# Reordering routing, table loads and the last layer's tail in a four-layer conditioned kernel

**Profile.** How to read it: one execution, slowest core, us unless ns; L and a number is a source line. 1 busy time by engine, 2 the same in 40 slices (tenths; PEclk the granted TensorE clock), 3 DMA queues, 4 the chain that set the end, 5 groups by cost and what they waited for, 6 DMA issues and landing times.

```text
span 141.1 us, 3239 instructions
## 1 busy us (share of the span) xinstructions
PE 118.1 (84%) x1083; PEld 91.1 (65%) x1083; DVE 89.0 (63%) x344; ACT 69.2 (49%) x154; POOL 74.7 (53%) x111
## 2 busy tenths in 40 slices
PE   4899769999899979688589679999999989969910
PEld 4777659898887424244133479899999879946600
DVE  2460736879779986487840188888788855133591
ACT  3008970769886787875300055655655650015500
POOL 3009572929680886748760007587887875000480
PEclk9999999999999999999986999999999999999995
DMA  2999999999920271011114997101110101640013
GB/s 42 318 405 397 347 407 396 409 409 318 207 51 8 34 128 57 0 57 38 57 38 41 142 126 186 44 37 42 56 42 37 60 37 56 184 118 0 0 37 112
DMA packets 23506, 19.33 MB, mean 137 GB/s; under 512 B 11378, under 2 KB 20627, under 8 KB 23491
## 3 DMA queue, kind: packets, MB, share of 16 engines
q1 hardware_dynamic: 17122, 15.13, 37.8%
q0 software_dynamic: 1248, 2.57, 5.1%
q10 hardware_dynamic: 5120, 1.43, 4.5%
HBM read 12.99 MB, written 4.63 MB: 125 GB/s over the span
## 4 chain that ended last, share of the span: by engine, by line
DVE 29%; PE 21%; POOL 19%; issue 13%; DMA 13%; DVEq 1%; ACT 1%; SPq 1%; ACTq 0%; POOLq 0%
PE bank L658 20%; DVE sb_tX L1308 6%; DVE sb_hlo L1313 5%; POOL sb_tX L381 5%; POOL paged L401 4%; POOL sb_rstd L340 4%; DMA sb_gb<-returned 4%; DMA sb_x_tok<-in_x 3%; DMA sb_page_room<-paged 3%; DVE sb_stats L1094 2%; POOL sb_x_tok L365 2%; DMA paged<-sb_rows,sb_slots 2%; DMA returned<-sb_w,sb_page_ends 2%; DVE sb_rows L1166 1%; DVE sb_mv L1097 1%
## 5 line engine op out<-in xcount | busy, mean ns | idle before, releaser
L451 POOL DMA_INDIRECT returned<-sb_w,sb_page_ends x23 | 26.1, 1135 | 19.1 <-ACT sb_w L615 13.6
L609 ACT ACTIVATE sb_hhi<-sb_tX 128x512 f16<-128x512 f32 x23 | 14.5, 631 | 24.5 <-DVE sb_tX L1308 24.5
L1308 DVE SCALAR_TENSOR_TENSOR sb_tX<-bank,sb_side 128x512 f32<-128x512 f32 x23 | 15.9, 692 | 11.3 <-PE bank L658 10.8
L340 POOL TENSOR_TENSOR sb_rstd<-sb_veps,sb_minus_half 128x2 f32<-128x2 f32 x16 | 11.4, 713 | 20.0 <-DVE sb_veps L1101 19.8
L658 PE MATMUL bank<-sb_w_high,sb_hhi 128*128 x92 | 16.8, 221 | 3.0 <-DVE sb_hlo L1313 3.0
L658 PE MATMUL bank<-sb_page_room,sb_w_high 128*128 128x128 f16 x184 | 17.8, 220 | 1.2 <-DMA sb_page_room<-paged 1.0
L658 PE MATMUL bank<-sb_wraw,sb_ident_split 128*128 128x512 f32 x32 | 16.7, 604 | 0.7 <-ACT sb_w_low L572 0.7
L658 PE MATMUL bank<-sb_w_low,sb_hhi 128*128 x92 | 16.6, 220 | 0.0
L658 PE MATMUL bank<-sb_w_high,sb_hlo 128*128 x92 | 16.6, 220 | 0.0
L658 PE MATMUL bank<-sb_page_room,sb_w_low 128*128 128x128 f16 x92 | 16.6, 220 | 0.0
L1313 DVE SCALAR_TENSOR_TENSOR sb_hlo<-sb_tX,sb_hhi 128x512 f16<-128x512 f32 x23 | 15.7, 682 | 0.1
(11 more groups left out here) (192 smaller groups left out, 265.0 us busy)
## 6 DMA issues: line engine op xcount, KB each, us to landing
sb_w<-in_layer_weights SPq DMA_DIRECT2D x8, 514.0 KB, 6.1
sb_wraw<-in_expert_weights SPq DMA_DIRECT2D x8, 512.0 KB, 10.3
sb_gb<-in_layer_rows SPq DMA_DIRECT2D x8, 192.0 KB, 6.6
paged<-sb_page_room SPq DMA_DIRECT2D x1, 1495.0 KB, 19.2
sb_x_tok<-in_x SPq DMA_DIRECT2D x4, 128.0 KB, 4.6
sb_gb<-returned SPq DMA_DIRECT2D x4, 128.0 KB, 3.0
sb_gb<-returned ACTq DMA_DIRECT2D x4, 128.0 KB, 5.0
out<-sb_f SPq DMA_DIRECT2D x4, 128.0 KB, 1.9
```

The lines of the kernel that those rows point to most:

```text
L340: g.tensor_tensor(rstd[:, which, two], veps[:, which, two], minus_half[:, :], ALU.pow).then_inc(S(f"rstd{which}"), 1)
L451: g.indirect_dma_start(returned, bass.IndirectOffsetOnAxis(ap=page_ends[:, j, 0:1], axis=0), yrow[:, j, :], None).then_inc(S("returned"), 16)
L609: a.activation(hhi[:, j % DEEP, :, :], hid[:, j % DEEP, :, :], ACT.Relu).then_inc(S("hhi"), 1)
L1308: done(v.scalar_tensor_tensor(hid[:, j % DEEP, :, :], up_ps[j % DEEP][:, :].rearrange("p (c n) -> p c n", c=C), 1.0 / SPLIT, bias.unsqueez ...
```

**Starting point.**

| what | value |
|---|---|
| median of 3 runs | 143.37 us (142.6 to 143.44) |
| the profiled execution's own time | 143.21 us |
| its span | 141.1 us |
| granted TensorE clock, mean | 0.978 of full |
| TensorE busy | 118.1 us (84%) |
| VectorE busy | 89.0 us (63%) |
| GpSimd busy | 74.7 us (53%) |
| ScalarE busy | 69.2 us (49%) |
| chain that ended last, largest shares | VectorE 29%, TensorE 21%, GpSimd 19%, issue 13%, DMA 13% |

**Reference program.**

```python
# layer 0: an expert MLP per batch, GELU, residual, layer norm
h = gelu(x @ Wi[idx0] + bi[idx0]);  r = h @ Wo[idx0] + bo[idx0] + x
f = layernorm(r) * gamma[idx0] + beta[idx0]
# layer 1: stencils along both axes (the mixed term is a gradient along both)
df = -(grad_x(A0*f) + grad_y(A1*f)) + 0.5*(grad2_x(B0*f) + grad2_y(B1*f)
     + grad_x(grad_y(B2*f)) + grad_y(grad_x(B2*f)))
x1 = maximum(f + df*dt, 0)
# layer 2: norm per token, norm over tokens, style from a subject, 8 experts, top 2
h = layernorm(x1) * ln_g + ln_b
h = (h - h.mean(tokens)) * rsqrt(h.var(tokens) + 1e-8)
gamma, beta = split(style_mlp(subj_emb[idx2]))
h = h * (softplus(gamma) + 1e-8) + beta
gates, idx = top_k(softmax(h @ router), 2);  gates /= gates.sum()
y = sum over the 2 chosen e of gate_e * (relu(h @ w1[e] + b1[e]) @ w2[e] + b2[e])
x2 = x1 + y
# layer 3: an adapter per batch, residual, layer norm
h = gelu(x2 @ down_W.T + down_b)
h = (h @ expert_W[idx3].T + expert_b[idx3]  if idx3 is valid else h) + domain_emb[idx3]
out = layernorm(h @ up_W.T + up_b + x2) * ln_gamma + ln_beta
```

**Change tried.** It has these parts. (1) ScalarE runs `softplus()` and the GELU table load after it behind the GELUs and the mixed term of stage one, not before them. (2) VectorE takes pair 2's moments ahead of pair 1's slots; GpSimd takes pair 2's root and affine ahead of pair 1's first scatter. (3) Pair 3's style affine is done on VectorE, between pair 2's choice and the rest of pair 2's routing, not on GpSimd. (4) ScalarE takes pair 2's style and high rows before later weight splits, and TensorE's weight products are split around pair 2's logits and places accordingly. (5) ScalarE loads the ends of pages 0 to 2 before the page loop and the rest behind the first page's relu. (6) `returned` comes in five loads, not eight: batches 0, 2-3 and 6-7 on the SP queue, 1 and 4-5 on the ACT queue. (7) The tail's turns, downs and ups are in a new order on TensorE and ScalarE, and the sums of TensorE that are done again later are one set, not three.

```diff
...
         block = ctx.enter_context(nc.Block())
-        def load_returned(queue, b):
-            queue.dma_start(yk[:, b, :, :], returned[2 * b * P:2 * (b + 1) * P, :].rearrange("(k p) n -> p k n", p=P)).then_inc(S(f"yk_in{b // 2}"), 16)
+        def load_returned(queue, first, last):
+            queue.dma_start(yk[:, first:last, :, :].rearrange("p b k n -> p (b k) n"),
+                            returned[2 * first * P:2 * last * P, :].rearrange("(c p) n -> p c n", p=P)
+                            ).then_inc(S(f"yk_in{first // 2}"), 16)
         @block.sync
         def _(sp):
...
                 sp.dma_start_transpose(xp[:, :, start * P:end * P], paged16[start * P:end * P, :]
                                        ).then_inc(S(f"page_in{k}"), 16)
             sp.wait_ge(S("returned"), 16 * PAGES)
-            for b in range(0, B, 2):
-                load_returned(sp, b)
+            load_returned(sp, 0, 1)
+            load_returned(sp, 2, 4)
+            load_returned(sp, 6, 8)
             for g in range(NP):
                 sp.wait_ge(S(f"z3_{g}"), 1 if g < 2 else 2)
                 sp.dma_start(out[2 * g:2 * g + 2, :, :].rearrange("b p n -> p b n"), z3[:, 2 * g:2 * g + 2, :]
...
             reciprocal_root(1, 3, 3)
             norm_shift(3)
             scatter_more(0, 3, 4)
-            scatter_more(1, 0, 1, True)
             reciprocal_root(2, 2, 2)
             style_affine(2)
+            scatter_more(1, 0, 1, True)
             reciprocal_root(2, 3, 3)
-            style_affine(3)
             scatter_more(1, 1, 4)
             scatter(2)
             scatter(3)
...
                                  ).then_inc(S("xn"), 1)
             def block2_style(n):
-                act.wait_ge(S("sc"), n + 1)
+                if n == 3:
+                    act.wait_ge(S("sc_3"), 1)
+                else:
+                    act.wait_ge(S("sc"), n + 1)
                 for b in (2 * n, 2 * n + 1):
                     a.activation(hTs[:, b, :], h1[:, n % 2, b % 2, :], ACT.Identity, bias=sc[:, b:b + 1], scale=sa[:, b:b + 1]
                                  ).then_inc(S("hTs"), 1)
...
                     act.wait_ge(S("warm"), 1)
                     block0_gelu(0)
                     block0_gelu(1)
-                    softplus()
-                    load_table(ACT.Gelu)
                 if n2 is not None:
                     block2_scale(n2)
                 if s + 1 < NP:
...
                 if s == NP - 1:
                     row_high(0)
                 block1_mixed(n0)
+                if s == 0:
+                    softplus()
+                    load_table(ACT.Gelu)
                 if n1 is not None and s < NP - 1:
                     block2_norm(n1)
                 if s == 1:
...
             split_low(5, 6)
             block2_scale(3)
             split_low(6, 7)
+            block2_style(2)
             split_high(6)
-            block2_style(2)
+            row_high(2)
             split_low(7, 8)
+            gates(2)
             block2_style(3)
-            row_high(2)
-            gates(2)
             split_low(8, 10)
             row_high(3)
             split_high(7)
...
             split_low(10, 4 * C)
             act.wait_ge(S("scattered"), 16 * 2 * B)
-            for k, (start, end) in enumerate(((0, 3), (3, PAGES))):
+            def load_ends(k, start, end):
                 act.dma_start(page_ends[:, start:end, :], paged[start * P:end * P, P:P + 2].rearrange("(j p) w -> p j w", p=P)
                               ).then_inc(S(f"ends_in{k}"), 16)
+            load_ends(0, 0, 3)
             def relu_high(j):
                 act.wait_ge(S("hid"), j + 1)
...
                 if on_page(j):
                     relu_high(j)
+                if j == 0:
+                    load_ends(1, 3, PAGES)
                 if on_page(j - 2):
                     results(j - 2)
...
                 ins.then_inc(S("xhat"), 1)
             act.wait_ge(S("returned"), 16 * PAGES)
-            for b in range(1, B, 2):
-                load_returned(act, b)
+            load_returned(act, 1, 2)
+            load_returned(act, 4, 6)
             tail_turn(0)
-            for g in range(NP + 1):
-                if g + 1 < NP:
-                    tail_turn(g + 1)
-                if g < NP:
-                    tail_gelu(g)
+            tail_gelu(0)
+            tail_turn(1)
+            tail_gelu(1)
+            tail_turn(2)
+            tail_turn(3)
+            tail_gelu(2)
+            tail_gelu(3)
             for g in range(2):
                 tail_norm(g)
...
             block2_turn(2)
             low_halves(6, 7)
             block2_turn(3)
-            low_halves(7, 10)
+            low_halves(7, 9)
             route_logits(2)
+            low_halves(9, 10)
+            route_places(2)
             low_halves(10, 11)
-            route_places(2)
             route_logits(3)
             low_halves(11, 14)
             route_places(3)
...
                 mm(pair(4 + n).rearrange("p b n -> p (b n)"), ident, x1[:, 2 * n:2 * n + 2, :].rearrange("p b n -> p (b n)"), stop=closed)
             pe.wait_ge(S("y"), PAGES)
-            for n in (1, 2, 3):
-                first_part_turned(n, True)
-                first_part(n - 1, True)
+            first_part_turned(1, True)
+            first_part(0, True)
             pe.wait_ge(S("adapt"), 1)
             first_part_turned(0, False)
             first_part(0, False)
...
             block3_turn(0)
             block3_straight(0)
+            block3_down(0)
             block3_turn(1)
-            block3_down(0)
+            block3_up(0)
+            block3_down(1)
             block3_turn(2)
-            block3_down(1)
-            block3_up(0)
             block3_straight(1)
             block3_turn(3)
             block3_down(2)
...
                 if s == 1:
                     style_scale()
+            def style_affine(n):
+                two = slice(2 * n, 2 * n + 2)
+                dve.wait_ge(S("rstd2"), n + 1)
+                kept(v.tensor_tensor(sa[:, two], rstd[:, 2, two], gam[:, two], ALU.mult), "sa_d")
+                own("sa_d")
+                kept(v.tensor_tensor(sm[:, two], mv[:, 2, two, 0], sa[:, two], ALU.mult), "sm_d")
+                own("sm_d")
+                done(v.tensor_tensor(sc[:, two], bet[:, two], sm[:, two], ALU.subtract), "sc_3")
             def route_rest(n):
                 row_low(n)
...
             block1_update(2)
             block1_update(3)
             route_choose(1)
-            route_rest(1)
+            row_low(1)
+            row_gate(1)
             block2_moments(2)
+            route_slots(1)
             block2_moments(3)
             route_choose(2)
+            style_affine(3)
             route_rest(2)
             route_choose(3)
             route_rest(3)
...
             def block3_in(n):
                 two = slice(2 * n, 2 * n + 2)
-                dve.wait_ge(S(f"yk_in{n}"), 32)
+                dve.wait_ge(S(f"yk_in{n}"), 32 if n == 0 else 16)
                 done(v.tensor_tensor(both[:, two, :], yk[:, two, 0, :], yk[:, two, 1, :], ALU.add), "both")
             def block3_sum(n):
```

**Forecast.** Work handed between engines in small pieces was taken as the bound, with three stretches on the path that sets the end. 0.4 + 1.1 + 1.5 = 3.0 us off 143.37, perhaps 0.1 more, gave 140.3 us, range 139.0 to 141.8.

**After the run.** Faster: a run takes 3.5% less time than it did.

The changed kernel takes 138.45 us (median of four runs, 137.77 to 140.08) against 143.41 us before (142.6 to 143.84). The ratio is 0.9645 with a 95% interval of 0.9581 to 0.9709: faster by 3.6%, or 5.0 us between the medians. The forecast was 140.3 us with a range down to 139.0. The profiled execution took 138.32 us with a span of 136.5 us, 4.6 us shorter than the span of before; the other 0.4 us of the difference between the medians lies outside these spans or between runs.

A forecast was written before the change was run, and what follows sets the result against it.

The forecast's parts named there:

- three stretches: Parts of the change on the path that sets the end: Start 0.4, Routing 1.1 and Tail 1.5 us, together 3.0 us.
- The shorter first load of page ends: Ahead of the page loop: loading fewer page ends first may add 0.1 us of gain to the sum.
- Routing: Pair 2's root on GpSimd 1.9 us sooner, less about 0.8 for affine 3 on VectorE: net 1.1 us, all reaching the pages.
- Start: Stage one on ScalarE: mixed term near 19.6, then 4.7 us of loads end near 24.5; most gain handed back, 0.4 us left.
- Tail: After the page loop: new product order, fewer early sums and pair 1 in one load bring pair 2's moments 1.5 us sooner.
- The other side: Tail: fewer early products idle TensorE, clock falls to 1.2 GHz, some 5 us more, near 145.3; slower by over 1%: 0.04.

**Why the prediction was right in direction and too small.**

The main cause of the measured gain is work reordered ahead of waits. The largest piece is pair 2's moments and root ahead of pair 1's slots and scatter, 1.4 us; in the tail, pair 0's down and up products ahead of later pairs' turns are 0.7 us. Beside them stand the split load of the page ends with 0.9 us, the table loads behind the mixed term with 0.6 us, and 0.7 us from an earlier landing of pair 1's rows in the tail, which no run ties to the change. The forecast summed three stretches to 3.0 us and added a tenth for the split; the kernel was faster than its range because that term was sized at about a ninth of what it was. With 0.9 us in its place the forecast is 139.5 us and the range begins at 138.2, and the measured 138.45 lies inside.

- **The shorter first load of page ends, taken as "may add 0.1": this is the step that failed.** The forecast gave no reason for so small a term; the load moves only kilobytes. But in the 4 us window ahead of the first page its 2,976 packets held the 16 DMA engines for 41.5% of their time while the first transposed pages were on the way, more than the pages' own 29.4%; with the load split it was 400 packets and 6.1%. The transposes landed 4.0 us after their issue before (median in that window) and 2.6 in the changed kernel. The first page product came 4.37 us after the issue of the transposes before, 3.67 in the changed kernel, where the unused products and not the page set it, and 2.8 to 3.2 in five other kernels with the split. From the issue of the transposes to the loads of the results it was 45.05 us before, 44.17 in the changed kernel and 43.91 to 44.03 in the five others with the split. Put into the kernel before alone, the split gave a ratio of 0.9882; taken out of the changed kernel alone, the ratio went from 0.9645 to 0.9744, and the landing was back at 4.1 us. The Trainium skill, DMA: Bandwidth & Descriptors, section Queues, rings and completion order, says that each DMA engine takes turns between the queues it has work for, a packet at a time; by that rule, a flood of tiny packets on one queue slows another queue's few useful ones. The trace agrees in the effect, the later landing; the turns themselves it does not show.
- **Routing, forecast net 1.1 us: mechanism right, one size off.** The earlier root was put at 1.9 us, less 0.8 us for the affine of pair 3 on VectorE. The choice of pair 2 did come 1.88 us earlier, counted from the first scatter (the two rows are 58.35 and 55.87, the first scatters 46.18 and 45.58). But the affine took 0.46 us: three operations some 0.2 us apart, as VectorE's small dependent operations beside it stand. 1.88 less 0.46 is 1.42, and pair 2's first scatter came 1.41 us earlier. With the old order put back alone, on VectorE, GpSimd, ScalarE and TensorE, it came 1.40 us later.
- **Start, forecast 0.4 us: right in mechanism, 0.6 measured.** Moving three table loads behind the mixed term lets that term run earlier, but the loads then stand ahead of the next GELUs and give most of it back: the mixed term moved by 1.52 us, the next GELUs by 0.54, the first scatter by 0.60. The forecast put the mixed term at 19.6 and the loads at 4.7 us; with the 0.38 us of the term itself that ends at 24.7, not at its 24.5. The rows have 19.45 and 4.62 us, which end at 24.45. Counted from the first GELU, whose input comes at another time in each execution, the first scatter stands at 35.00 us before and at 34.33 to 34.90 in five profiles with the loads late. The loads take 1.28 us each, and their starts are 1.57 and 1.62 us apart. The Trainium skill, ScalarE: Activation LUTs, section What ACT_TABLE_LOAD costs, has 1,283 ns for the load, with which the trace agrees, and a drain of some 1,380 ns beside it, which this trace does not show: the first load starts 0.03 us after the mixed term ends. The measurement decides. Putting softplus back early cost 0.9 us in ratio, in two groups of runs 1.6 us apart; the quicker group, at the higher mean clock, was as fast as the change, so its timed runs do not show the 0.6 us.
- **Tail, forecast 1.5 us: 1.42 measured, about half of it by the order and half perhaps by luck.** From TensorE's turn of pair 1 to pair 2's moments it was 7.20 us before and 7.21 with the split alone, and 6.46 to 6.51 in all five kernels with the new order: 0.74 us. The other 0.68 us came from pair 1's rows, whose sum started 4.81 us after the issue of the loads and not 5.49. The forecast counted on that, from the five loads, but it is not shown that they brought it: the landing varied from 4.55 to 5.92 us in five profiles with five loads and from 3.70 to 5.49 in three with eight. With eight loads put back alone the ratio was 0.9679, 0.5 us more, and with the tail's old order put back alone 0.9742, 1.4 us more, each with an interval of about 1 us.
- **The other side, a fall of the clock in the tail from thinner early products: not seen in the changed kernel's profile.** It was seen once, with the old order and the full three sets of early sums, so not from thinner products: TensorE idled 1.52 us for pair 1, the granted clock went to 0.50, the lower of its two levels (1.2 GHz), and the run took 145.04 us against about 140.1 in the four other runs. The forecast's price of 5 us was right, its trigger was not what the run showed. In that profile pair 1 landed latest of all eight, 5.92 us after the issue of the loads; whether that is what let the clock fall stays open.

By their own measures the terms are 1.41 (routing), 0.88 (split), 0.74 and 0.68 (tail) and 0.60 (start), or 4.31 us of the 4.6 by which the span shrank. Of the rest 0.24 lies between pair 2's first scatter and the issue of the transposes, which varied from 11.12 to 11.50 us in the six other kernels, and is not tied to a part of the change. By the ratios of the four undone parts (1.8, 1.4, 1.4, 0.9) they sum to some 5.4 us, against 5.1 by the ratio of the whole. These ratios have intervals of about 1 us to either side and cannot divide the sum more finely.

**What to carry to other kernels.**

Price a DMA that shares the engines with a critical one by its packets and the engine time they took in that window, not by its bytes, and move the part that isn't needed yet behind the critical one. When a block of work is moved off a path, follow it to its new place: it gives back what the next user of its engine must wait. Where in-order engines serve several pairs, let the next pair's first link run ahead of the last pair's leaf work; the price is the few small operations that now stand in front, 0.2 us each here.

**What the runs showed of the hardware that was not expected.**

- With the page-ends load whole, 0.02 MB in 2,976 packets took 41.5% of all 16 DMA engines in a window of 4 us.
- The 16 unused products took 3.63 us in six of the profiles and 5.31 us in two, before and changed, where the granted clock fell; in the changed kernel that slower pace, not the page, set the start of the loop. With the clock held, the page set it again.
- With the page-ends load whole and the clock held through the unused products, TensorE waited 3.04 us for the first page, and the granted clock was then 0.50 from 78 to 82 us. From the first page product to the loads of the results it took 42.33 us, against 40.50 to 41.20 in the seven other profiles.
- Where softplus came early, TensorE waited, and in two of three profiles its clock then fell to between 0.50 and 0.72 for some 4 us; the first scatter came at 47.80 and 48.16 us instead of 46.18. Why it fell in some executions and not in others stays open.
